# Value products gathered into one 32-column stretch per two heads, with three of eight score chunks tiled instead of four

**Profiler page.** One profiled execution on the slowest core, in us unless ns is written; L12 is line 12 of the kernel. 1 busy time (PEld: TensorE's weight loads), 2 busy tenths in 40 slices (PEclk: granted clock), 3 DMA queues, 4 the chain that ended last, 5 costly groups with the idle time before them and its releaser, 6 DMA issues.

```text
span 627.8 us, 13144 instructions
## 1 busy us (share of the span) xinstructions
PE 567.7 (90%) x5199; PEld 305.3 (49%) x5199; DVE 447.5 (71%) x1338; ACT 359.9 (57%) x442; POOL 106.2 (17%) x119
## 2 busy tenths in 40 slices
PE   5799989999999999999999999999998659888880
PEld 4343545455455455545545545554554355337730
DVE  7588686889789789878978978899803686323323
ACT  3566767766766766766676676676685213123420
POOL 6610079800000130000000000000000000720054
PEclk9899999999999999999999999999999957999995
DMA  4410113032421650101101011010057000113323
GB/s 105 107 52 5 44 52 125 27 60 47 67 50 25 92 176 2 39 14 28 39 13 30 3 38 40 1 40 10 19 172 230 1 0 2 48 57 98 99 64 104
DMA packets 45124, 34.90 MB, mean 56 GB/s; under 512 B 4712, under 2 KB 41832, under 8 KB 44968
## 3 DMA queue, kind: packets, MB, share of 16 engines
q1 hardware_dynamic: 37368, 22.10, 13.1%
q0 software_dynamic: 2768, 9.61, 6.6%
q10 hardware_dynamic: 4928, 2.36, 1.3%
HBM read 22.92 MB, written 10.49 MB: 53 GB/s over the span
## 4 chain that ended last, share of the span: by engine, by line
PE 75%; DVE 11%; issue 4%; ACT 3%; DMA 3%; POOL 2%; SPq 0%; ACTq 0%; POOLq 0%; DVEq 0%
PE psum L600 15%; PE psum L495 15%; PE psum L404 10%; PE psum L414 10%; PE psum L371 5%; DVE junk L424 3%; PE psum L923 3%; PE psum L1419 2%; PE psum L381 2%; POOL kd L837 2%; PE psum L850 2%; PE psum L852 2%; PE psum L858 2%; PE psum L509 1%; ACT work L665 1%
## 5 line engine op out<-in xcount | busy, mean ns | idle before, releaser
L424 DVE CUSTOM_DVE_ANT_0 junk<-psum,logits 128x512 bf16<-128x512 f32 x512 | 340.7, 690 | 68.3 <-PE psum L404 33.5
L665 ACT ACTIVATE work<-psum 128x1024 f32<-128x1024 f32 x256 | 251.3, 1021 | 97.0 <-PE psum L600 96.3
L600 PE MATMUL psum<-qd,kd 128*128 128x256 bf16 x1024 | 155.4, 273 | 0.6 <-DMA qd<-cT 0.2
L495 PE MATMUL psum<-work,v_aug 128*9 128x256 f32 x2048 | 151.8, 379 | 0.0
L600 PEld LDWEIGHTS psum<-qd,kd 128*128 128x128 bf16 x1024 | 98.4, 98 | 50.6 <-issue 13.7
L404 PE MATMUL psum<-kd,qz 128*128 128x512 bf16 x286 | 109.2, 384 | 4.8 <-DMA qz<-work 2.6
L414 PE MATMUL psum<-kd,qz 128*32 128x512 bf16 x904 | 89.1, 384 | 5.8 <-DVE row_max L424 5.8
L495 PEld LDWEIGHTS psum<-work,v_aug 128*9 128x9 f32 x2048 | 51.5, 90 | 42.2 <-issue 2.9
L404 PEld LDWEIGHTS psum<-kd,qz 128*128 128x128 bf16 x286 | 27.8, 97 | 57.2 <-DVE row_max L424 40.6
L414 PEld LDWEIGHTS psum<-kd,qz 128*32 128x32 bf16 x904 | 23.5, 94 | 47.1 <-DVE row_max L424 24.0
L817 POOL MEMSET work<- 128x128 f32 x1 | 0.2, 209 | 262.9 <-PE psum L495 262.9
(11 more groups left out here) (202 smaller groups left out, 511.4 us busy)
## 6 DMA issues: line engine op xcount, KB each, us to landing
qd<-q_parts SPq DMA_DIRECT2D x24, 96.0 KB
sorted_tokens<-zero_rows POOLq DMA_DIRECT2D x8, 256.0 KB, 5.2
kd<-L_ffn_gate_up_proj SPq DMA_DIRECT2D x1, 2048.0 KB, 10.2
kd<-sorted_tokens SPq DMA_DIRECT2D x8, 256.0 KB, 2.7
expert_outputs<-kd ACTq DMA_DIRECT2D x8, 256.0 KB, 2.3
qd<-q_parts SPq DMA_DIRECT2D x24, 64.0 KB
k_parts<-kd POOLq DMA_DIRECT2D x6, 256.0 KB, 2.8
kd<-k_parts POOLq DMA_DIRECT2D x6, 256.0 KB, 6.6
```

What stands on the lines that cost most here:

```text
L424: dve.tensor_tensor_reduce(out=junk[:, c % 2, :], in0=psum[:, S1B + c % 2, :], in1=logits[:, t % 2, nt, half * CH:(half + 1) * CH], scale= ...
L495: mm = pe.matmul(avp[32 * j:32 * j + DH + 1, g % 2, :], v_aug[:, vb, m, g * GH + j, :], probs[:, g % 2, j, m, :], start=(m == 0), stop=(m ...
L600: mm = pe.matmul(s2p[:, m, :], kd[:, b, h, keys], qd[:, h, :], start=False, stop=True, skip_group_check=True)
L665: act.activation(probs[:, g % 2, h % GH, 4 * st:4 * st + 4, :], s2p[:, 4 * st:4 * st + 4, :], ACT.Exp).then_inc(exp_done, 1)
```

**Timings so far.**

| what | before |
| --- | --- |
| median of three runs | 642.52 us |
| the profiled execution's own time | 629.49 us |
| its span | 627.8 us |
| mean granted TensorE clock | 0.969 |
| PE busy | 567.7 us (90%) |
| DVE busy | 447.5 us (71%) |
| ACT busy | 359.9 us (57%) |
| score chunks' reductions, L424 | 512, mean 690 ns, 68.3 us idle before them |
| share of the last chain on PE, on DVE | 75%, 11% |

**Task.**

```python
# x: (2, 1024, 128), 16 heads of 8; attention is the part that the change touches
pre = silu(x @ Wpre + bpre)
logits = einsum('bnc,bmc->bnm', pre, pre) / sqrt(c)
q, k, v = heads(x @ Wq), heads(x @ Wk), heads(x @ Wv)
score = einsum('bhnd,bhmd->bhnm', q, k) / sqrt(dh)
attn = softmax(pi[0] * logits[:, None] + score, axis=-1)
out = merge(einsum('bhnm,bhmd->bhnd', attn, v)) @ Wproj + bproj
...
# around it: layernorm with modulation, then a mixture of 16 experts, top 1, and a shared one
```

**Modification.** Both value stretches of two heads now stand behind the second one, with four value products in a row. Its head has chunk 0 full, then both score steps, and its chunks 1, 2 and 3 are tiled and stand ahead of the first three value products. The other head of the pair has four full chunks and no value product. The number of matmuls for scores and values is otherwise as before.

```diff
-                    if more and (st == 0 or not values):
+                    pair_end = values and h % 2 == 1
+                    if more and (st == 0 or not pair_end):
                         pe_score_chunk(pe, ahead, ah, 2 * st)
...
                     mm.then_inc(s2_done, 1)
-                    if more and st == 0:
-                        pe_score_chunk(pe, ahead, ah, 1)
-                    elif more and not values:
-                        pe_score_chunk(pe, ahead, ah, 3)
-                    if values and st == 1:
-
-                        if h % GH == 0:
+                    if more and not pair_end:
+                        pe_score_chunk(pe, ahead, ah, 2 * st + 1)
+                    if pair_end and st == 1:
+
+                        if h % GH == 1:
                             pe.wait_ge(exp_done, t * STEPS + 8 * g)
...
-                        for m in range(2 * (h % GH), 2 * (h % GH) + 2):
-                            if more:
-                                pe_score_chunk_tiled(pe, ahead, ah, 2 + m % 2)
+                        for m in range(2 * (h % GH) - 2, 2 * (h % GH) + 2):
+                            if more and m % 4 < 3:
+                                pe_score_chunk_tiled(pe, ahead, ah, 1 + m % 4)
                             mm = pe_values(pe, b if g else before(blk)[1], (g - 1) % GROUPS, m)
```

**Forecast.** TensorE was taken to set the pace in attention, with added waits for VectorE: 2.2 us a block over some 6.5 blocks is 14, less 1.2 in the last block, about +13 us, to 655 us, range 645 to 666.

**Effect.** The kernel now needs 3.6% more time.

The changed kernel takes 658.36 us (median of four runs, 656.19 to 659.95) against 641.76 us for the kernel before, run beside it (633.71 to 642.76). The quotient of these medians is 1.026; the ratio of the fast runs alone, by which the two are compared, is 1.0356, with an interval of 1.0276 to 1.0435: slower. The profiled execution took 657.7 us, with a span of 656.0 us and a mean granted TensorE clock of 0.962.

The account below looks back on a forecast made before the run.

Parts of the forecast that it names:

- The switches: Attention blocks, TensorE: two changes between full and 32-column work per pair of heads instead of four, 0.11 us each, 0.22 us saved.
- The stands for VectorE: Plain pair of heads: TensorE waits about 0.40 us at the third chunk and at the next head's first; 5.64 becomes 6.22 us.
- What hides behind extra work: Attention blocks: extra TensorE work hides an estimated 6 of 16 stands, so a block gains 10 x 0.40 - 8 x 0.22 = 2.2 us.
- VectorE as the only limit: Score chunks in attention: TensorE's added stands all come from waiting for VectorE to release one of two banks, about 0.40 us each.
- The way to the other side: Attention blocks: stands hide nearly everywhere behind extra work or existing waits, only switches count, about 630 us; faster given 0.10.
- The last block: Last attention block, heads without score chunks: 1.2 us saved.
- the sum of 13 us: Whole kernel: 2.2 us a block over some 6.5 blocks with score chunks, 14 us, less 1.2 in the last block.

**Why the prediction was right in its direction and size, and where its steps missed.**

The main cause of the slowdown is that with the value products gathered behind every second head, TensorE's other work stands close together there, and TensorE has to wait for the engines that empty its buffers, of which there are two each: VectorE, which reduces the score chunks, and close behind it ScalarE, which takes the exponentials of the score products. A pair of heads without extra work (logits, transposes) went from 5.64 us, all of it work of TensorE, to 6.16 us: 0.22 us saved by two changes fewer between full and 32-column matmuls, and 0.74 us of standing. Blocks 2 to 6 took 54.73 us each in place of 52.72. With VectorE's reductions shortened from 0.69 to 0.42 us the changed kernel's block took 53.00 us, and with ScalarE's exponentials halved too 51.25 us, below the 52.04 of the old order with the same two cuts.

- **The time.** Forecast were 655 us with a range of 645 to 666; measured were 658.36 us against 641.76.
- **The switches** between full and 32-column work were put at 0.11 us each, two fewer a pair. The trace before has this as 0.32 against 0.21 us for a full chunk and 0.33 against 0.22 for a tiled one, and the changed kernel keeps these durations. With both other engines quick the saving shows, 0.8 us a block of the 1.8 forecast. Small stands that were left, 0.18 us in a plain pair, are part of the rest. "TensorEngine Tiling (Array Packing)" in the Trainium skill, section "Key Properties", says that a change of the tiling mode drains TensorE. The 0.11 us a switch agree with that.
- **The stands for VectorE** were forecast as two of 0.40 us in a plain pair, 6.22 us in all. The pair took 6.16, and the chain goes through three reductions one behind another (0.69, 0.64, 0.60 us). The step holds: 0.74 us of standing against 0.80.
- **What hides behind extra work** was estimated at 6 of 16 stands in a block, with 2.2 us lost a block. The middle blocks lost 2.0, which is 3.8 us of stands against the 4.0 forecast. Not all of them are for VectorE, as the forecast had it: one in a block is for an exponential.
- **The step that missed: VectorE as the only limit.** The way to the other side was put as "the stands hide, so the switches count alone: about 630 us". There is a second limit close behind. A score step waits for the exponential of the step two before it, and with the value products gone from between the steps four of them follow one another. With the full score chunks spaced evenly and the gathered stretch kept, a plain pair took 6.11 us, with two exponentials, 1.95 us, on its chain, and the later blocks 55.30 us, no better than the 54.73 of the change itself. (That kernel as a whole took 669.28 us, most of the excess from a wait for a DMA in two blocks.) With shorter reductions alone the changed kernel's pair took 5.89 us, waiting for the same exponentials. So taking VectorE's stands away would not have given 630 us.
- **The last block missed in sign.** Its heads without score chunks were to save 1.2 us. There ScalarE all but sets the pace, and in the trace two such heads took 4.16 us before and 5.08 after: behind value products of 1.84 us in one piece ScalarE stood for up to 1.26 us, where with two pieces of 0.98 us it stood for 0.33 at most in the last eight heads. The attention part of the last block grew by 4.6 us, from 39.9 to 44.5, and 3.4 of them lie behind its sixth head.
- **One cost was not seen at all.** In the first block of the changed kernel's profile a cast of VectorE (128x16, else 0.20 us) took 6.14 us beside a GpSimd memset of 6.49 us, and TensorE stood for 5.72 us. With the cast written as a maximum the changed kernel took 652.39 us, 6 us less. The kernel before so edited took 633.96 us; unedited, its runs are in two clusters, near 633 and near 641 us. With the cast out of the way the two differ by 18.4 us. By the medians of the unedited ones, with 641.76 for the one before, they differ by 16.6, and by the profiles of the unedited ones by 28.2 (656.0 against 627.8). The profiled run of the kernel before had escaped the long cast, which makes some 6 us of the last figure, and some 4 us lie behind attention: there the edited kernels took 153.2 us (before the change) and 150.1 (changed), the unedited ones 149.0 and 150.0, with the same instructions at a granted clock of 0.85 to 0.88.
- **Where the sum of 13 us fell short.** Between the profiles of the two kernels with the maximum, attention grew by 21.5 us. 16.9 of that lie ahead of the last block, for which 14 were forecast (the first block alone grew by 4.0), and 4.6 in the last block in place of -1.2.

That 655 came so near 658.36 is in part luck. The forecast started from 642.52 us, the median of three runs that lie where the slower cluster lies, and the changed kernel's profile holds the long cast, so that it nearly cancels between them. Free of it, 633.96 + 13 = 647 us stand against 652.39, and some 3 us more that attention lost were won back behind it, by the same instructions at another granted clock.

What stays open is which of the kernel's runs before the change have the long cast: none of the slower ones was profiled.

**What to carry to other kernels.**

Before work is gathered to save switches on the engine that sets the pace, write down for each buffer between it and the others how long the consumer needs, and check the new order against it: here both the score chunks (two banks, 0.6 to 0.7 us a reduction) and the score steps (two halves, 0.97 us an exponential) had been spaced by the value products that were taken from between them. Look for the second limit behind the first, since undoing only the first may gain nothing (blocks of 55.30 us with the chunks spaced evenly, 54.73 without). And compare a profile block by block before believing its whole: here 6 of its microseconds were one cast in one block.

**What the runs showed of the hardware.**

A VectorE cast from float32 to bfloat16 of 128x16 elements, both in SBUF, did not finish while a GpSimd memset was running: it took 6.14, 5.45, 5.63 and 5.64 us in the profiles of four kernels, each with the value products gathered, and ended each time within 0.1 us of the memset's end. In the kernel before the change it started 0.34 us ahead of the end of an earlier memset, took 0.40 us, and was over as the next memset began. A TENSOR_TENSOR maximum of the same tensor with itself ran through the same memset in 0.23 us. "SBUF — State Buffer" in the Trainium skill, section "SBUF: two separate sides", tells of a pair of ports that VectorE and GpSimd share, held for a whole instruction by whichever comes first; VectorE needs it in its 2-port modes, and with two inputs from SBUF only against a GpSimd instruction that reads SBUF.
